# Two attentions of a six-stage kernel: tiled scores and values, a subtraction on another engine, rows added on TensorE

**Profiler page.** How to read it: one execution, slowest core, us unless ns; L and a number is a source line. 1 busy time by engine, 2 the same in 40 slices (tenths; PEclk the granted TensorE clock), 3 DMA queues, 4 the chain that set the end, 5 groups by cost and what they waited for, 6 DMA issues and landing times. The chain is left out here.

```text
span 1892.4 us, 29021 instructions
## 1 busy us (share of the span) xinstructions
PE 1546.2 (82%) x10076; PEld 1291.6 (68%) x10076; DVE 1124.3 (59%) x2239; ACT 894.9 (47%) x1583; POOL 889.9 (47%) x740
## 2 busy tenths in 40 slices
PE   4787878888968985957089998989696799989994
PEld 1566566667746885954058888876585688878883
DVE  7667879769857965546844555446856533323323
ACT  4797786989734444626042335535233422222221
POOL 0489697899832326930001126021000626596473
PEclk8799998999989996987569999989897899989997
DMA  3011001011030035613000000011004531233035
GB/s 127 4 43 46 23 24 46 23 46 45 24 104 1 1 124 189 205 63 102 1 1 1 1 1 2 1 61 30 1 1 156 185 89 68 76 133 119 29 123 203
DMA packets 54570, 119.12 MB, mean 63 GB/s; under 512 B 14448, under 2 KB 35443, under 8 KB 46884
## 3 DMA queue, kind: packets, MB, share of 16 engines
q1 hardware_dynamic: 45556, 84.38, 13.0%
q0 software_dynamic: 8448, 32.91, 5.4%
q10 hardware_dynamic: 432, 0.03, 0.0%
HBM read 92.78 MB, written 24.43 MB: 62 GB/s over the span
## 5 line engine op out<-in xcount | busy, mean ns | idle before, releaser
L867 POOL TENSOR_TENSOR HC<-H,CB 128x512 f32<-128x512 f32 x256 | 321.3, 1280 | 98.6 <-DVE H L767 87.5
L448 PE MATMUL ps<-ident,UT 128*128 128x128 f32 x1024 | 165.8, 287 | 45.0 <-DVE H L767 25.8
L448 PEld LDWEIGHTS ps<-ident,UT 128*128 128x128 f32 x1024 | 122.6, 146 | 112.3 <-DVE H L767 46.6
L594 ACT ACTIVATE UT<-DTXT,BT 128x512 f32<-128x512 f32 x256 | 181.9, 713 | 29.6 <-PE ps L448 29.1
L767 DVE TENSOR_TENSOR_SCAN H<-dA,ps 128x512 f32<-128x512 f32 x128 | 152.0, 1211 | 61.3 <-PE ps L448 47.9
L604 ACT ACTIVATE dA<-DT,nA 128x512 f32<-128x512 f32 x256 | 182.0, 712 | 10.2 <-DVE H L767 7.4
L767 DVE TENSOR_TENSOR_SCAN H<-dA,HL,ps 128x512 f32<-128x512 f32 x128 | 158.4, 1269 | 26.3 <-PE ps L448 22.1
L457 PE MATMUL ps<-ident,HC 128*128 128x128 f32 x1024 | 156.8, 281 | 16.4 <-POOL HC L867 14.8
L2252 DVE TENSOR_TENSOR f_XN<-f_XN,ps 128x1024 f32<-128x1024 f32 x39 | 47.6, 1221 | 163.6 <-PE ps L160 163.6
L457 PEld LDWEIGHTS ps<-ident,HC 128*128 128x128 f32 x1024 | 121.7, 145 | 24.4 <-POOL HC L867 23.5
L158 PE MATMUL ps<-f_W,f_DIT 128*128 x312 | 129.0, 414 | 8.8 <-POOL f_W L1958 7.1
(11 more groups left out here) (548 smaller groups left out, 4271.4 us busy)
## 6 DMA issues: line engine op xcount, KB each, us to landing
CB<-m_c_rows SPq DMA_DIRECT2D x16, 1024.0 KB, 4.7
f_w<-in_f_w SPq DMA_DIRECT2D x16, 1024.0 KB, 5.3
f_stage<-in_f_w POOLq DMA_DIRECT2D x15, 1024.0 KB, 5.3
f_stage<-in_f_w SPq DMA_DIRECT2D x9, 1024.0 KB, 5.7
f_xn_rows<-f_XN SPq DMA_DIRECT2D x8, 512.0 KB, 10.8
f_W<-f_y_rows SPq DMA_DIRECT2D x4, 1024.0 KB, 8.9
f_rows_in<-f_DI SPq DMA_DIRECT2D x23, 128.0 KB, 2.5
f_DI<-f_rows_in SPq DMA_DIRECT2D x23, 128.0 KB, 3.3
```

What stands on the lines that cost most here:

```text
L448: ins = pe.transpose(PS[4 + G % UR][:, t * P:(t + 1) * P], UT[:, n % 2, t, c * P:(c + 1) * P], g.ident[:, :])
L594: act.activation(UT[:, N % 2, t, :], DTXT[:, k % 2, t, :], ACT.Copy, scale=BT[:, k % 2, t, n:n + 1]).then_inc(ut_ready, 1)
L867: pool.tensor_tensor(HC[:, y, :], H[:, s, :], CB[:, n // 4 % CR, n % 4, :], ALU.mult).then_inc(hc_ready, 1)
```

**Starting point.**

- median of 3 runs: 1896.73 us (1893.15 to 1897.22)
- span of the profiled execution: 1892.4 us
- TensorE (PE) busy: 1546.2 us, 82%
- VectorE (DVE) busy: 1124.3 us, 59%
- ScalarE (ACT) busy: 894.9 us, 47%
- GpSimd (POOL) busy: 889.9 us, 47%
- dense attention, from its first transfers to the next stage's first instruction: about 539 to 690 us
- sparse attention, the same: about 1262 to 1430 us

**Task.**

```
q = (layernorm(x) @ Wq + bq) * 16**-0.5 ; k = ctx @ Wk + bk ; v = ctx @ Wv + bv   # by heads
scores = einsum('bhqd,bhkd->bhqk', q, k)
dense:  scores += -log(distances + 1e-9) * abs(distance_scaling); attn = softmax(scores)
sparse: attn = sparsemax(scores)          # clip(scores - tau, 0), tau per row and head
x = x + einsum('bhqk,bhkd->bhqd', attn, v) @ Wo + bo
```

**Modification.** Scores: keys and queries are permuted on the host so that a group of four heads lies in 32 partitions, and eight matmuls per tile use 32 rows each, four row groups into four banks. Values: sixteen matmuls write 32 columns each in place of ten of 128. In the dense attention GpSimd subtracts the maximum. X is added in PSUM by a matmul with the identity, and ScalarE copies the sum back, for all dense tiles and the first nine sparse ones. The sparse tiles go in two groups (nine, seven), with GpSimd subtracting the threshold, and two sets of banks by turns. Loads have semaphores of their own, and the statistics for the next layer norm are computed at the end of both stages.

```diff
+FIRST = 9
+PW = 2 * SK
+G4 = 4
...
         hmask = sb("hmask", [P, HALF])
-        KBD = sb("KBD", [P, 2, B, HALF, SK])
+        pmask = sb("pmask", [P, 2])
+        KBD = sb("KBD", [P, KD, B, 2, SK])
...
+        kept = FIRST if sparse else NT
+        groups = ((0, FIRST), (FIRST, NT))
+        def room(i):
+            return 0 if sparse and i % 2 else 4
...
+                pool.wait_ge(o_loaded, 32)
+                pool.wait_ge(ln.xn_ready, NT)
+                for j in range(4):
+                    rows = g.X[:, 4 * j:4 * j + 4, :]
+                    pool.tensor_tensor(rows, rows, bo[:, :].unsqueeze(1).to_broadcast([P, 4, D]), ALU.add).then_inc(bo_added, 1)
+                def subtract(n):
+                    pool.wait_ge(mx_ready, n + 1)
+                    pool.tensor_tensor(SC[:, n % 2, :, :], SC[:, n % 2, :, :],
+                                       mx[:, n % 2, :].unsqueeze(2).to_broadcast([P, NH, SK]), ALU.subtract).then_inc(sub_ready, 1)
+                def scale(n):
+                    pool.wait_ge(rs_ready, n + 1)
+                    pool.tensor_tensor(PN[:, n % 2, :, :], PN[:, n % 2, :, :],
+                                       rs[:, n % 2, :].unsqueeze(2).to_broadcast([P, NH, SK]), ALU.mult).then_inc(pn_ready, 1)
+                if sparse:
+                    for k, (first, last) in enumerate(groups):
+                        pool.wait_ge(th_ready, k + 1)
+                        for i in range(first, last):
+                            if i >= 2:
+                                pool.wait_ge(tpa_ready, 3 * (i - 1))
+                            pool.tensor_tensor(PN[:, i % 2, :, :], SC[:, i, :, :],
+                                               th[:, i * NH:(i + 1) * NH].unsqueeze(2).to_broadcast([P, NH, SK]),
+                                               ALU.subtract).then_inc(pn_ready, 1)
+                else:
+                    for n in range(NT + 1):
+                        if n < NT:
+                            subtract(n)
+                        if n >= 1:
+                            scale(n - 1)
...
                 def scores(i):
...
+                    bank0 = score_bank(i)
+                    for k in range(KD):
+                        for r in range(G4):
+                            e = slice(32 * r, 32 * r + 32)
+                            ins = pe.matmul(PS[bank0 + r][:, k * PW:(k + 1) * PW], QT[e, k, i * P:(i + 1) * P],
+                                            KBD[e, k, i // TB, :, :].rearrange("p h s -> p (h s)"), start=True, stop=True)
                     ins.then_inc(sc_ready, 1)
                 def transpose_weights(i):
                     pe.wait_ge(pn_ready, i + 1)
                     weights = PN[:, i % 2, :, :].rearrange("p h s -> p (h s)")
+                    before = i - 2 if sparse else i - 1
                     for h in range(2):
-                        if i >= 1:
-                            pe.wait_ge(pta_ready, 3 * (i - 1) + h + 1)
+                        if before >= 0:
+                            pe.wait_ge(pta_ready, 3 * before + h + 1)
                         for m in range(NCH - 1):
-                            ins = pe.transpose(PS[4 + h][:, m * P:(m + 1) * P], weights[:, h * HW + m * P:h * HW + (m + 1) * P],
+                            ins = pe.transpose(PS[room(i) + h][:, m * P:(m + 1) * P], weights[:, h * HW + m * P:h * HW + (m + 1) * P],
                                                g.ident[:, :])
                         ins.then_inc(tpa_ready, 1)
-                    if i >= 1:
-                        pe.wait_ge(pta_ready, 3 * i)
+                    if before >= 0:
+                        pe.wait_ge(pta_ready, 3 * before + 3)
                     for h in range(2):
-                        ins = pe.transpose(PS[6][0:LASTW, h * P:(h + 1) * P], weights[:, (h + 1) * HW - LASTW:(h + 1) * HW],
+                        ins = pe.transpose(PS[room(i) + 2][0:LASTW, h * P:(h + 1) * P], weights[:, (h + 1) * HW - LASTW:(h + 1) * HW],
                                            g.ident[:, :])
                     ins.then_inc(tpa_ready, 1)
                 def weigh_values(i):
                     if i == 0:
                         pe.wait_ge(vbd_ready, 16 * 2 * B)
-                    if i >= 1:
-                        pe.wait_ge(otc_ready, i)
+                    before = i - 2 if sparse else i - 1
+                    if before >= kept:
+                        pe.wait_ge(x_ready, before - kept + 1)
+                    elif before >= 0:
+                        pe.wait_ge(x_kept, before + 1)
                     pe.wait_ge(pta_ready, 3 * (i + 1))
                     for h in range(2):
...
+                        for step in range(2):
+                            for r in range(G4):
+                                m = r + step
+                                w = P if m < NCH - 1 else LASTW
+                                c = slice(32 * r, 32 * r + 32)
+                                ins = pe.matmul(PS[room(i) + 3][c, h * P:(h + 1) * P], VBD[0:w, i // TB, h, m, c],
+                                                PT[0:w, i % 2, h, m, :], start=(step == 0), stop=(step == 1))
                     ins.then_inc(ot_ready, 1)
+                def project(i):
+                    out = PS[room(i) + 3][:, D:2 * D]
+                    if i == 0:
+                        pe.wait_ge(o_loaded, 32)
+                        pe.wait_ge(bo_added, 4)
+                    pe.wait_ge(otc_ready, i + 1)
+                    if i < kept:
+                        pe.matmul(out, g.ident[:, :], g.X[:, i, :], start=True, stop=False)
+                    for h in range(2):
+                        ins = pe.matmul(out, OT[:, i % 2, h * P:(h + 1) * P], wo[:, h, :],
+                                        start=(h == 0 and i >= kept), stop=(h == 1))
+                    ins.then_inc(o_ready, 1)
...
-                        scores(j).then_inc(sc_ready, 1)
-                    elif j < 2:
-                        round_(j)
+                        scores(j)
+                    elif j < 3:
+                        if j >= 1:
+                            pe.wait_ge(sc_used, j)
+                        scores(j)
                 pe.wait_ge(q_used, KD * (T // 512))
                 if sparse:
                     for i in range(T // 512, NT):
...
                             pe.wait_ge(sc_copied, i)
                         else:
                             pe.wait_ge(sc_copied, i - 1)
-                        scores(i).then_inc(sc_ready, 1)
+                        scores(i)
                     pe.wait_ge(sc_copied, NT)
...
+                    for k, (first, last) in enumerate(groups):
+                        pe.wait_ge(top_ready, k + 1)
+                        pe.transpose(PS[0][0:2, 0:P], top[:, :], g.ident[:, :]).then_inc(topt_ready, 1)
+                        for n in range(first, last + 2):
+                            if n < last:
+                                transpose_weights(n)
+                            if first <= n - 1 < last:
+                                weigh_values(n - 1)
+                            if first <= n - 2 < last:
+                                project(n - 2)
+                else:
+                    for n in range(2, NT + 3):
+                        if n >= 3:
+                            weigh_values(n - 3)
+                        if n + 1 < NT:
+                            pe.wait_ge(sc_used, n + 1)
+                            scores(n + 1)
+                        if n >= 3:
+                            project(n - 3)
+                        if n - 2 < NT:
...
+                def outputs(i):
+                    if i >= 2:
+                        act.wait_ge(o_ready, i - 1)
                     act.wait_ge(ot_ready, i + 1)
...
+                    act.activation(OT[:, i % 2, :], PS[room(i) + 3][:, 0:D], ACT.Copy).then_inc(otc_ready, 1)
+                def keep_rows(i):
+                    act.wait_ge(o_ready, i + 1)
+                    act.activation(g.X[:, i, :], PS[room(i) + 3][:, D:2 * D], ACT.Copy).then_inc(x_kept, 1)
+                if sparse:
+                    for first, last in groups:
+                        for n in range(first, last + 2):
+                            if n < last:
+                                turned(n)
+                            if first <= n - 1 < last:
+                                outputs(n - 1)
+                            if first <= n - 2 < min(last, kept):
+                                keep_rows(n - 2)
+                else:
+                    for n in range(1, NT + 3):
+                        if n <= NT:
+                            exponentials(n - 1)
+                        if n >= 3:
+                            outputs(n - 3)
+                            keep_rows(n - 3)
+                        if 0 <= n - 2 < NT:
...
+                        dve.memset(told[0:1, :], 0.0).then_inc(th_ready, 1)
+                    for i in range(FIRST):
```

(120 more changed lines are left out.)

117 lines of the change are left out of this document (26 added, 91 removed).

**Effect.** Change in run time: -2.6%.

The changed kernel takes 1849.51 us (median of 4 runs, 1846.07 to 1850.17) beside 1896.85 us for the kernel before, a ratio of 0.9737 (95% interval 0.9717 to 0.9757): 47 us less. The prediction was 1838 us, in a range of 1819 to 1864.

What follows compares the result with a forecast made beforehand. Nearly full VectorE and TensorE bound the dense attention, then one ring of 5.6 us per tile; TensorE the sparse one. Savings of 25 + 31 + 3, about 59 us, gave 1838 us, between 1819 and 1864.

Steps and rivals of the forecast that it cites:

- Both engines are full in the dense attention, so both must fall: Dense attention: VectorE and TensorE busy 92.9 and 91.8 of 100 us, each working 6.6 us on a tile.
- The matmuls run side by side: scores 0.7 us, values 1.2 us per tile: TensorE, dense tiles: run side by side in four tiles, scores fall from 2.3 to 0.7 us, values from 2.4 to 1.2.
- The strongest way to a slower kernel: Column tiles of 32 don't run side by side: values 4 us, dense ring 8.4 us, kernel about 1915 us; slower 0.05.
- A closed chain of waits of about 5.6 us sets the dense pace where 7 were needed, 20 us in all: Dense attention: transposes 1.4, copies 0.8, values 1.2, exponential and output copy 1, projection 1.2 us; single value and output banks.
- The 5.3 us of statistics ahead of the next stage are saved: Stage after the dense attention: its 5.3 us of statistics go into the dense tail, making 25 us in all.
- The first sparse thresholds come 15 us sooner: Sparse attention: scores arrive at TensorE's pace in the 55 us before the weights; cheaper scores bring first thresholds 15 us sooner.
- The sparse tiles give another 20 us less a gap of 4: Sparse attention, 16 tiles: TensorE's 4.9 us per tile fall to near 3.7, 20 us less a 4 us gap between groups.
- Loads waited for one by one give 3 us: Loads: waiting for each one separately gives 3 us.
- The sum: Whole kernel: 25 + 31 + 3, about 59 us saved.

**Why the prediction was right, and where it was not.**

**The main cause.** The gain is TensorE's time per tile, made usable by less work on VectorE. With the scores and values as wide matmuls again and all else kept, the kernel took 1913.4 us, 18 us more than the kernel before measured beside it (1894.9). With only the scores in four row tiles and the values in four column tiles, and nothing else changed, it took 1871.8 us, 29 us less (1900.8). Together it took 1849.5 us, 47 us less (1896.9). In the dense attention the two support each other: alone they moved the stage from 153.6 us to 171.9 and to 150.8, together to 132.5. In the sparse one the tiled matmuls alone gave 22 of the 33 us and the other parts alone under 5; which of these others (the two groups, GpSimd's subtraction, two sets of banks, the loads) gives the rest was not separated.

**"Both engines are full in the dense attention, so both must fall"**: right. Tiled matmuls alone left a tile there at 6.85 us (before: 6.68), because VectorE has 6.6 us of work on it; the rest of the 6.85 is VectorE waiting for a TensorE that ran at a lower granted clock (0.87, against 1.00 before) once it had idle time. Handing the subtraction back to VectorE in the changed kernel stretched a tile from 5.29 to 6.07 us and the stage by 8.4 us, though the total moved only from 1849.5 to 1852.4 us.

**"The matmuls run side by side: scores 0.7 us, values 1.2 us per tile"**: right in size, 0.81 and 1.09 us. With the values wide again the kernel took 1888.4 us, with the scores of full height 1874.5 us. The strongest way to a slower kernel, values at 4 us per tile, did not occur.

**"A closed chain of waits of about 5.6 us sets the dense pace where 7 were needed, 20 us in all"**: a chain through TensorE and ScalarE does set the pace, at 5.29 us against 6.68 before, and the stage fell by 21.1 us (with the statistics at its end, which the prediction counted apart). In part that was luck. The 7 came from 100 us over 14 tiles, in a stretch that began before the stage had reached its steady pace. The chain left out the scores, yet with scores of full height, 1.53 us longer, a tile took 1.34 us more. They filled the place of the 1 us that it gave to an exponential and the output copy: X was added 0.66 us behind the values, and in that time TensorE computed scores. And the reason given, a single bank for values and output, was not the wait that ended last: X had been copied out at 618.4 us, and the next values began at 619.98, when ScalarE's copy of the last transposes was done, 0.89 us of idle TensorE. As the rows read, TensorE's program order closes this chain; no run tried another order.

**"The 5.3 us of statistics ahead of the next stage are saved"**: this step failed. The rows of that stage were normalised 5.2 us sooner, but its real transposes began only 0.5 us sooner and the stage took 162.8 us before and after. TensorE begins it with 64 transposes of the identity, 7.2 us that had been hidden behind the statistics; now the real transposes queue behind them. With 16 in place of 64 the stage took 159.8 us, where seven profiles with 64 gave 162.7 to 167.9. The prediction removed work that ended last without asking what ended second.

**"The first sparse thresholds come 15 us sooner"**: right. The first subtraction with a threshold stands 79.3 us into the stage before and 65.1 us after, 14.2 us sooner, the loads' part included. The scores were TensorE's before, one tile every 2.07 us; with 0.81 us of matmul ScalarE's copies of 1.20 us set the pace, one every 1.09 us (successive copies overlap).

**"The sparse tiles give another 20 us less a gap of 4"**: right within 3 us; they fell from 88.4 to 69.2 us, 19.2 us. A steady tile took 4.45 us before and takes 3.60 in the first group and 3.17 in the second, and the 6.67 us that TensorE waited for VectorE around the second thresholds are gone. The gap is there: TensorE stands idle for 3.9 us between the groups, and VectorE waits 6.19 us for a transpose that stands behind the first group in TensorE's order.

**"Loads waited for one by one give 3 us"**: part of it shows, and it was not isolated. The matmuls for the keys began 4.1 us into the dense attention instead of 10.9, but the first scores only 22.4 instead of 24.2: they then waited 2.50 us for VectorE's four products for the keys, which took 9.32 us beside GpSimd's long additions. In the sparse attention the first copy of scores came 4.1 us sooner in the stage, cheaper scores among the causes.

**The sum.** 59 us were forecast; the attentions fell by 54.4 us and the kernel by 47. The 4.6 us between 59 and 54.4 are the 5.3 us that the next stage kept, less a small surplus of the other terms. The remaining 7 us lie in stages with the same instructions, which took 10.3 us more in this pair of profiles; their first part varied from 535.4 to 545.3 us over eight kernels. Why it does stays open. The first stretch in which the two differ (150 to 200 us) shows a granted clock of 0.86 beside 0.93, but a kernel with 0.82 there needed only 537.4 us for the part. From 300 to 350 us the clock was 0.86 in the two kernels with the longest part (544.5 and 545.3 us) and 0.91 to 0.93 in the six others; that is a coincidence of numbers and no shown cause.

**What to carry to other kernels.**

When two engines are each over 90% busy in a stage, a repair of one alone may pay little: here the tiled matmuls alone gave 3 us in the dense attention, the other parts alone cost 18 us, and together they gave 21, so price them as a pair. Matmuls that fill only a part of the array, masked block-diagonal ones above all, can be cut into row or column tiles, and even 16 small ones in place of 10 wide took less than half the time in fp32 (1.09 against 2.47 us). An engine that gains idle time can lose a part of it to a lower granted clock. Before counting work as saved at the head of a stage, look for what was hidden behind it, also what was put there on purpose.

**What the runs showed of the hardware.**

Long additions on GpSimd held up VectorE. The four products for the keys (154 columns each) took 9.32 us while GpSimd added 1024 columns at a time, and 2.81 us where it added 256 at a time. Timeline of VectorE and then GpSimd in the changed kernel:

```profile
558.26 9.32 DVE L1298 TENSOR_TENSOR a_KBD<-a_KT,a_pmask 128x154 f32<-128x154 f32 x4
```

```profile
557.76 9.64 POOL L1039 TENSOR_TENSOR X<-X,a_bo 128x1024 f32<-128x1024 f32 x4 [11.31 <-DVE a_xn L96]
```

It goes both ways. In the sparse attention the thresholds of the second group run beside GpSimd's subtractions; by groups of instructions (count, busy us, mean ns) the same operations take 3.0 us where the last product, after GpSimd had finished, took 1.1, and two of GpSimd's subtractions took 6.75 us instead of 4.5:

```profile
L1321 DVE TENSOR_TENSOR XT<-a_QT,a_rank 128x896 f32<-128x896 f32 x1 | 3.1, 3075 | 0.0
L1323 DVE SCALAR_TENSOR_TENSOR XT<-XT,a_QT 128x896 f32<-128x896 f32 x1 | 3.0, 3024 | 0.0
...
L1326 DVE TENSOR_TENSOR a_QT<-a_QT,XT 128x896 f32<-128x896 f32 x1 | 1.1, 1081 | 0.0
```

```profile
1329.31 6.75 POOL L1057 TENSOR_TENSOR a_PN<-a_SC,a_th 128x1232 f32<-128x1232 f32 x2 [1.35 <-PE ps L1121]
```

The Trainium skill has the rule in "SBUF — State Buffer", section "SBUF: two separate sides": the two engines share one pair of ports as an exclusive lock, held for a whole instruction, among others when VectorE has two SBUF inputs while GpSimd reads SBUF. The trace agrees: the four products took 2.3 us each on average, about as long as one of GpSimd's additions beside them, where the shortest such product took 0.3 us. In the dense attention TensorE waited 2.50 us for these products before its first scores. With the shorter additions that wait was gone, but a wait of 2.73 us for ScalarE came in its place, and the stage was only 0.8 us shorter. In the sparse one the slower thresholds cost little, since VectorE waited 6.19 us afterwards in any case. In the steady dense tiles VectorE's maximum and sums read one SBUF operand and its bias addition one from PSUM, and they kept their 1.44 and 1.57 us beside a GpSimd that was 81% busy.

TensorE's clock fell where the engine had idle time. With the tiled matmuls alone in the kernel before, its eight transposes took 1.97 us behind 3.08 us without work and 1.10 us behind 0.88 us without work, and the granted clock of the stretch was 0.87 where the kernel before, busy 97% of it, had 1.00.
